# Row maxima: one 24-row transpose and small transfers in place of eight 3-row transposes and a wide copy

### What does this kernel compute?

```python
xn = _layernorm(x)
qkv = xn @ qkv_w.T + qkv_b                     # q, k, v: (1, 2048, 16, 16)
scores = einsum("bqhd,bkhd->bhqk", q, k) * HD ** -0.5
scores = where(causal, scores + slope * (pos_k - pos_q), NEG)
attn = softmax(scores, axis=-1)
s = einsum("bhqk,bkhd->bqhd", attn, v).reshape(b, s, d) @ out_w.T + out_b
g = silu(mixture_of_experts(xn))
x = x + s * g
```

### What was edited?

The maxima's three rows of the B operand move from the front of its partition block to the end (64 to 66 becomes 118 to 120), and the other B rows start at partition 64. The eight transposes of a chunk (2 heads x 4 query tiles, each 128x3 to 3x128) become one, 128x24 to 24x128. ScalarE copies its result into a new small buffer MT, and one step later issues two transfers, one for each head, that spread 12 of its rows over three rows of OPS. Each chunk's first B score waits for these two transfers instead of for the copy.

```diff
-ROWS_MAX = slice(HALF_ROWS, HALF_ROWS + 3)
+ROWS_MAX = slice(HALF_ROWS + ROWS, HALF_ROWS + ROWS + 3)
...
+        MT = sb("MT", [24, 2, P], F16)
...
-        MTP = PS[7][ROWS_MAX, :].bitcast(BF16).rearrange("r (j n) -> r j n", j=2)
+        MTP = PS[7][0:6 * TC, 256:256 + P // 2].bitcast(BF16)
...
+        mrow = [sem(f"mrow{s}") for s in range(NC)]
...
             def load_rows(h, half, done):
-                base = (HALF_ROWS + 3) * half
+                base = HALF_ROWS * half
...
             def load_parts(h, half, cols, done):
-                base = (HALF_ROWS + 3) * half
+                base = HALF_ROWS * half
...
             def max_rows(m):
                 act.wait_ge(mt_ps, m + 1)
+                if m >= 2:
+                    act.wait_ge(mrow[(m - 2) % NC], 32 * ((m - 2) // NC + 1))
+                act.activation(MT[:, m % 2, :], MTP, ACT.Copy, scale=1 / UNIT).then_inc(mt_copied, 1)
+
+            def rows_out(m):
                 p, a = m // NC, ORDER[m % NC]
-                act.activation(OPS[ROWS_MAX, ds(2 * p % 4, 2), 0, CH * a:CH * a + CH], MTP, ACT.Copy,
-                               scale=1 / UNIT).then_inc(mt_copied, 1)
+                act.wait_ge(mt_copied, m + 1)
+                for j in range(2):
+                    act.dma_start(OPS[ROWS_MAX, (2 * p + j) % 4, 0, CH * a:CH * a + CH].rearrange(
+                        "j (q t) -> j q t", q=TC), MT[3 * TC * j:3 * TC * j + 3 * TC, m % 2, :]).then_inc(mrow[m % NC], 16)
...
                 if n - 1 in TURN_AT:
                     max_rows(TURN_AT[n - 1])
+                if n - 2 in TURN_AT:
+                    rows_out(TURN_AT[n - 2])
...
             def score_b(tile):
                 if tile % PER_PAIR == OFF[c]:
-                    pe.wait_ge(mt_copied, NC * p + c + 1)
+                    pe.wait_ge(mrow[c], 32 * (p + 1))
...
             def turn_maxima(m):
                 pe.wait_ge(max_part, 5 * m + 5)
-                for j in range(2):
-                    for q in range(TC):
-                        last = pe.transpose(MTP[:, j, P * q:P * q + P], NP[:, m % 2, j, :, q], MASK[:, 2, :],
-                                            tile_position=(0, HALF_ROWS))
-                last.then_inc(mt_ps, 1)
+                pe.transpose(MTP, NP[:, m % 2, :, :, :].rearrange("p j i q -> p (j i q)"), MASK[:, 2, :]).then_inc(mt_ps, 1)
```

### What does the profiler show before the change?

One profiled execution on the slowest core, in us unless ns is written; L12 is line 12 of the kernel. 1 busy time (PEld: TensorE's weight loads), 2 busy tenths in 40 slices (PEclk: granted clock), 3 DMA queues, 4 the chain that ended last, 5 costly groups with the idle time before them and its releaser, 6 DMA issues.

```text
span 790.1 us, 15209 instructions
## 1 busy us (share of the span) xinstructions
PE 676.7 (86%) x5530; PEld 323.3 (41%) x5530; DVE 603.3 (76%) x1222; ACT 504.9 (64%) x990; POOL 279.0 (35%) x458
## 2 busy tenths in 40 slices
PE   2479768886879999999999899999999989888885
PEld 1235444443324344444444434444444434333333
DVE  5999877579876788788788778988888888786432
ACT  2266694762366777776766666777677677676441
POOL 2314442006734242532333334243333333367112
PEclk9888889995598999999999999999999999999897
DMA  9720323635447444334655633342336450253011
GB/s 295 240 92 0 100 74 97 212 101 174 156 149 135 92 110 122 95 108 92 108 109 84 115 101 91 103 110 87 113 100 113 90 105 18 61 181 92 28 41 40
DMA packets 75894, 85.68 MB, mean 108 GB/s; under 512 B 33209, under 2 KB 59324, under 8 KB 75452
## 3 DMA queue, kind: packets, MB, share of 16 engines
q1 hardware_dynamic: 71114, 74.05, 36.0%
q0 software_dynamic: 3280, 8.98, 3.6%
q10 hardware_dynamic: 1426, 1.67, 0.7%
HBM read 39.54 MB, written 27.53 MB: 85 GB/s over the span
## 4 chain that ended last, share of the span: by engine, by line
PE 56%; ACT 14%; DVE 10%; POOL 8%; issue 7%; DMA 3%; SPq 1%; POOLq 0%; ACTq 0%; DVEq 0%
PE bank L1584 14%; PE bank L1519 10%; PE bank L1478 8%; ACT PR L843 5%; PE bank L1543 4%; PE bank L1492 4%; POOL x_rows L587 4%; PE bank L1350 4%; POOL W L598 2%; PE bank L1393 2%; PE bank L1627 2%; ACT OPS L824 2%; DVE PM L1243 2%; PE bank L1602 2%; DMA qk_parts<-TG 1%
## 5 line engine op out<-in xcount | busy, mean ns | idle before, releaser
L843 ACT ACTIVATE PR<-bank 128x512 f32<-128x512 f32 (+3 forms) x640 | 313.9, 534 | 162.4 <-PE bank L1543 91.6
L1243 DVE TENSOR_REDUCE PM<-bank 128x1 f32<-128x512 f32 (+3 forms) x640 | 358.7, 604 | 69.7 <-PE bank L1519 51.2
L1543 PE MATMUL bank<-OPS 57*128 57x512 f16 (+3 forms) x640 | 200.6, 357 | 24.4 <-ACT PR L843 19.7
L1519 PE MATMUL bank<-OPS 54*128 54x512 f16 (+3 forms) x640 | 193.3, 368 | 9.1 <-DVE PM L1243 5.5
L1584 PE MATMUL bank<-PR,VS 128*17 128x512 f32 (+3 forms) x1280 | 158.1, 546 | 0.0
L1519 PEld LDWEIGHTS bank<-OPS 54*128 54x128 f16 x640 | 47.3, 95 | 165.8 <-DVE PM L1243 122.5
L1478 PE MATMUL bank<-WB 128*128 128x256 f16 x552 | 77.3, 277 | 4.5 <-DMA WB<-x_rows 2.8
L1543 PEld LDWEIGHTS bank<-OPS 57*128 57x128 f16 x640 | 52.8, 93 | 67.4 <-ACT PR L843 60.6
L621 POOL CAST POSB<-YT 128x256 f16<-128x256 f32 x46 | 18.2, 397 | 160.5 <-DVE YT L1145 160.5
L1553 PE MATMUL bank<-MASK 64*128 64x64 bf16 x512 | 59.1, 197 | 0.0
L1478 PEld LDWEIGHTS bank<-WB 128*128 128x128 f16 x552 | 48.3, 99 | 20.3 <-issue 6.1
(11 more groups left out here) (185 smaller groups left out, 938.5 us busy)
## 6 DMA issues: line engine op xcount, KB each, us to landing
WB<-W SPq DMA_DIRECT2D x23, 512.0 KB
OPS<-qk_parts SPq DMA_DIRECT2D x60, 192.0 KB
x_rows<-PR SPq DMA_DIRECT2D x23, 256.0 KB, 3.3
WB<-in_w SPq DMA_DIRECT2D x23, 256.0 KB
y_rows<-XT SPq DMA_DIRECT2D x23, 256.0 KB, 2.7
W<-in_w SPq DMA_DIRECT2D x6, 512.0 KB, 7.7
XT<-in_b SPq DMA_DIRECT2D x23, 128.0 KB, 2.8
XO<-in_x SPq DMA_DIRECT2D x4, 512.0 KB, 12.9
```

Source lines behind the costliest of these rows:

```text
L843: act.activation(PR[:, tile % RING, off:CH], PS[2 + tile % 2][:, off:CH], ACT.Exp, scale=1 / SCORE).then_inc(b_exped, 1)
L1243: dve.tensor_reduce(PM[:, c % 2, j, xq, gg:gg + 1], bank[:, 0:width], AX.X, ALU.max).then_inc(a_reduced, 1)
L1519: last = mm(bank[:, 0:width], OPS[ROWS_A, slot, 0, P * (TC * a + xq):P * (TC * a + xq) + P], OPS[ROWS_A, slot, 1, CH * gg:CH * gg + width] ...
L1543: last = mm(bank[:, off:CH], OPS[ROWS_B, slot, 1, P * k:P * k + P], OPS[ROWS_B, slot, 0, CH * b + off:CH * b + CH], start=True, stop=k < T ...
```

### How long did it take before?

| | before |
|---|---|
| median of 3 runs | 790.77 us |
| the profiled execution, its time and span | 791.94 us, 790.1 us |
| busy: TensorE, VectorE, ScalarE, GpSimd | 676.7, 603.3, 504.9, 279.0 us |
| chain that ended last: PE, ACT, DVE | 56%, 14%, 10% |
| of it: the copy into OPS, L824 | 2% |

### Faster or slower?

Run time went up by 3.5%.

| | before | after |
|---|---|---|
| median | 791.19 us (4 runs, 785.31 to 791.94) | 816.75 us (4 runs, 815.41 to 822.51) |
| after / before | | 1.035, 95% interval 1.029 to 1.041 |
| the profiled execution, time and span | 791.94, 790.1 us | 820.4, 818.6 us |

The change makes the kernel about 26 us slower. The forecast was 783 us, faster. Some executions of the kernel before were slow ones, at a lower granted clock; medians and ratios are of the fast ones.

The account below looks back on a forecast made before the run. The prediction took TensorE to set the pace in the attention loop, with ScalarE deciding now and then. 790.8 - 13 (transposes) - 5 (copy) + 8 (issues) + 3 (landing waits) gave about 784; it predicted 783 us, range 768 to 798.

Parts of the forecast that it names:

- TensorE sheds 13 us with seven transposes less: Attention loop, TensorE: one 24-row transpose replaces eight, taking 0.4 us off 32 times, 13 us in all.
- The narrower copy of the maxima gives 24 us of ScalarE, of which 4 to 7 us reach the end: ScalarE's copy: about 0.25 us instead of 1.01, 32 times; the bank-7 hand-over passes on 4 to 7 us.
- An issue holds ScalarE 0.44 to 0.48 us, 30 us in all, and 8 us of it count: ScalarE's 64 transfer issues: 30 us, with 8 us charged for delaying exponentials that TensorE waits for.
- Rows land in 2.9 us, within the 3.0 us of four exponentials, and eight waits cost 3 us: Longest chunk of each pair: landing nearly hidden behind four exponentials; eight waits of up to 0.5 us cost 3 us.
- way to the other side: Attention loop: ScalarE's issues stop it, rows land 1 to 2 us late; about 803 us; slower by over 1% given 0.18.

### Why was the prediction wrong?

The forecast was 783 us; measured were 816.8 us, slower by 3.5% (2.9% to 4.1%). The main cause is two costs of moving the maxima's rows by DMA where a copy by ScalarE had put them: issuing the 64 transfers, 27 us (797.8 us with transfers that nothing waits for, 770.7 us without any; both kernels leave the maxima out of the scores), and waiting for them to land at the boundaries between pairs, 19 us (816.8 us with the wait, 797.8 us without). What the change was to win it won: with neither transfers nor the wait the kernel took 770.7 us, 19 us below the 789.6 us of before. 789.6 - 19 + 27 + 19 is the 816.8 us, by how the runs were chosen; that the two costs are real on their own is shown by other runs. With the next pair's loads held back until the rows had landed, the complete kernel took 797.4 us; with the issues alone added to the kernel before, 806.4 us beside 790.6 us.

- Step: TensorE sheds 13 us with seven transposes less. Right in kind, too large: eight 24-row transposes in place of one cost 8.2 us (778.9 against 770.7 us), 0.26 us a chunk where 0.4 us had been read off busy time (the forecast's own 0.61 less 0.15 us would be 0.46; one such transpose took 0.23 us). By the spread of the runs it is 4 to 12 us, so how much too large is uncertain. That a part of such a run of small matmuls fills time in which TensorE waits anyway fits this, and is not shown.
- Step: The narrower copy of the maxima gives 24 us of ScalarE, of which 4 to 7 us reach the end. The copy went from 1.01 to 0.254 us as forecast, and 10.7 us reached the end, by subtraction (789.6 us for the kernel before, 778.9 us with eight transposes, the narrow copy and no transfers). The term was too small. That these two terms, 18 us, come near the 19 us won is luck: one was too large and the other too small.
- Step: An issue holds ScalarE 0.44 to 0.48 us, 30 us in all, and 8 us of it count. This is the first step that failed. The issue took 0.72 us, 46 us in all, and 27 us counted. The forecast took the duration from transfers of another shape. And it took ScalarE's 162 us of idle time as room, though its own first sentences said that the engines hand score tiles round in order, and B scores have two banks. What the exponential under way did not cover of each pause of 1.47 us, 30.0 us in all, went on to the end almost whole. In the kernel with the wide copy the same issues cost less, 16 to 18 us by the times, because the copy and an exponential ran beside them: 15.9 us were left uncovered, and they too passed on whole.
- Step: Rows land in 2.9 us, within the 3.0 us of four exponentials, and eight waits cost 3 us. This is the second step that failed. In quiet stretches the estimate was right: the packets were through 2.2 us after the first issue. But at the pair boundary SyncE, which issues the operand loads, had just issued the next pair's loads, and at one such place not one packet of ScalarE's queue moved in 4.3 us while the loads held 16.7% of the engines. The first B scores of the last chunks came 12.8 us late in sum, and the wait was worth 19 us: after an idle stretch of 3.94 us TensorE's granted clock was 0.59 for the next 11 us, from 1.00 ahead of it, and the kernel fell another 3.2 us behind there.
- Why the loads held the rows up: both ran on the same few DMA engines. The rows' two transfers are 30 packets, 24 of them data, so three more each; a 192 KB load moved 58 to 70 GB/s at 16.7 to 18.0% of 16 engines. Where the two met, a packet of the load started 13 to 15 ns after 22 of the 24 packets of the rows: they took turns. Cutting each load of 48 rows into three of 16 rows, at the same place in the order, gave 799.9 us. The source of an old load has the three parts outermost, that of a new one 16 rows. The Trainium skill, DMA: Bandwidth & Descriptors, in "Why a DMA increments its semaphore by 16 and not by 1", has a transfer use the largest number of engines up to 16 that divides the slowest dimension on both sides, and, where SyncE or ScalarE issues it, the lowest-numbered ones. By it the rows and the old loads have 3 engines, the same three, and the new loads 16. The trace agrees with the three, by packets and share, and with their being the same, by the turns; it does not show their numbers.
- The forecast's way to the other side, late rows and issues that stop ScalarE, named both mechanisms and put them at 803 us (its own terms, half of 30 us and 12 us against 13 us, add up to 805). It gave rows 1 to 2 us of delay where the longest step was 4.3 us, and left the clock out.

Left open: why at that boundary the rows' packets did not mix with those of the first load, which ended 3.8 us after their issue, and from 4.5 us on did mix with the second one's. The Trainium skill, DMA: Bandwidth & Descriptors, in "Issuing engines are not separate DMA queues", says that transfers of all issuers run on the same 16 engines and interleave. The second stretch (38 packets of SyncE's queue and 30 of ScalarE's in 2.4 us) agrees with that; the 4.3 us before it do not look like it.

### What carries over to other kernels?

A small transfer in place of an engine's copy has three prices: the issuer's time, read from issues of that very shape; the landing, read beside the loads that are in flight at that point of the schedule; and, if the wait is microseconds long, TensorE's clock after it. Idle time in an engine's row is no room for a pause when two engines hand two buffers to and fro: here what the work under way did not cover of a pause went through almost whole (27 of 30 us, and 17 of 16). Before a latency-bound transfer is put in, see what is issued in the microseconds ahead of it, and over how many engines each of them spreads.

### What did the runs show of the hardware?

- The time for which an issue holds its engine differs by shape: 0.72 us for 12 rows of 256 bytes onto 3 partitions, 0.73 us for a load of 48 rows of 4 KB, 0.42 us for one of 16 such rows (medians), 0.36 to 0.54 us for ScalarE's first loads.
- Issuing starts while ScalarE's work ahead of it still runs: two issues of 1.47 us left 0.93 us idle behind one exponential, and 0.62 us behind a 1.01 us copy and one.
- A load of 48 rows of 4 KB moved at 58 to 70 GB/s; one of 16 rows landed 1.7 us after its issue in the median.
- Two queues were not independent: a transfer on ScalarE's queue moved its first packet 1.4 us after the issue when nothing was ahead, and 4.0 to 5.3 us after it at the first four pair boundaries, amid loads and fetches of SyncE's queue. Packets of both queues took turns on the same engines, 13 to 15 ns from the start of a 256-byte packet to the start of the next 4 KB one.
